# A two-layer graph network: the middle's chunks projected behind their turns, and layer 1's vector work in another order

## The edit

In the middle, TensorE turned chunk c+1 ahead of projecting chunk c; now it turns chunk c and projects it right behind. The last chunk's z goes to `z_tab` in four stores of one tile each, every one behind the scaling of its tile. In layer 1, VectorE makes the one-hot matrix of group g ahead of its wait for the gathered rows, and `hot_t` of group g+1 ahead of the messages of g; both stood behind the messages. At the end of layer 1 the turn of the last group but one goes ahead of the sum of the last.

```diff
--- before.py
+++ after.py
@@ -742,8 +742,8 @@
             if layer == 1:
                 x_part(c0 if fast else 0)
             if fast:
+                turn_lagged(RING - 2, GROUPS - 2, False)
                 sum_lagged(RING - 1, GROUPS - 1, False)
-                turn_lagged(RING - 2, GROUPS - 2, False)
                 turn_lagged(RING - 1, GROUPS - 1, False)
             else:
                 sum_first(RING - 1, GROUPS - 1)
@@ -842,6 +842,9 @@
                     finish((u - LAG1) % RING, g - LAG1)
                 else:
                     dve.drain()
+                if not (first_round(i) and g < 2):
+                    dve.wait_ge(L.agg_ready, g - 1)
+                make_onehot_psum(u % 2, offsets(g))
                 dve.wait_ge(L.rows_in[u], 16 * J * (i + 1))
                 dve.tensor_tensor(js(score[:, 0, :]), js(score[:, 2, :]), rows[:, u, :, D:ROW], ALU.add)
                 dve.tensor_scalar(score[:, 1, :], score[:, 2, :], es_top[:, 0:1], None, ALU.add)
@@ -942,6 +945,8 @@
                 else:
                     if fast:
                         score_edges(i, u, g)
+                    if fast:
+                        make_hot_t(i, u + 1, g + 1)
                     dve.wait_ge(L.summed, g + 1)
                     for q in range(2):
                         js = slice(q * J // 2, (q + 1) * J // 2)
@@ -953,11 +958,8 @@
                         dve.tensor_tensor(z, z, w.unsqueeze(3).to_broadcast([P, J // 2, HEADS, HEAD_D]),
                                           ALU.mult).then_inc(L.msg_ready, 1)
                 if fast and layer == 1:
-                    make_hot_t(i, u + 1, g + 1)
-                    if not (first_round(i) and g < 2):
-                        dve.wait_ge(L.agg_ready, g - 1)
-                    make_onehot_psum(u % 2, offsets(g))
-                elif not (first_round(i) and g == 0):
+                    return
+                if not (first_round(i) and g == 0):
                     finish((u - 1) % RING, g - 1)
             if fast and layer == 1:
                 make_hot_t(0, 0, 0)
@@ -1267,16 +1269,22 @@
             for c in range(CHUNKS):
                 if c + 4 < CHUNKS:
                     load_x(c + 4)
-                sp.wait_ge(l_zc, TILES * (c + 1))
-                sp.sem_inc(passed, 1)
-                sp.dma_start(table_rows(z_tab, c), z_sb[c % 2][0:SUB, :, 0:ROW]).then_inc(l_zout[c % 2], 16)
+                if c == CHUNKS - 1:
+                    for s in range(TILES):
+                        lo = c * CHUNK + s * SUB
+                        sp.wait_ge(l_zc, TILES * c + s + 1)
+                        sp.dma_start(z_tab[lo:lo + SUB, :], z_sb[c % 2][0:SUB, s, 0:ROW]).then_inc(l_zout[c % 2], 16)
+                else:
+                    sp.wait_ge(l_zc, TILES * (c + 1))
+                    sp.sem_inc(passed, 1)
+                    sp.dma_start(table_rows(z_tab, c), z_sb[c % 2][0:SUB, :, 0:ROW]).then_inc(l_zout[c % 2], 16)
                 sp.wait_ge(l_split, c + 1)
                 sp.sem_inc(passed, 1)
                 sp.dma_start(table_rows(ed_parts, c),
                              ed_split[0:SUB, c * TILES:(c + 1) * TILES].rearrange("p s q h -> p s (q h)")).then_inc(
                                  l_eout[c % 2], 16)
             for b in range(2):
-                sp.wait_ge(l_zout[b], 16 * STEPS)
+                sp.wait_ge(l_zout[b], 16 * (STEPS + (TILES - 1) * b))
                 sp.wait_ge(l_eout[b], 16 * STEPS)
             sp.wait_ge(l_tail, 16)
             sp.wait_ge(mode_ready, 1)
@@ -1355,7 +1363,7 @@
                 pool.sem_inc(l_split, 1)
             pool.drain().then_inc(layer1.acc_zero, 1)
             for b in range(2):
-                pool.wait_ge(l_zout[b], 16 * STEPS)
+                pool.wait_ge(l_zout[b], 16 * (STEPS + (TILES - 1) * b))
             for u in range(RING):
                 pool.wait_ge(layer1.idx_in[u], 16)
                 gather(layer1, z_tab, ROW, u)
@@ -1420,11 +1428,9 @@
                         last = pe.matmul(psum[0:SUB, 2 + s, 0:D + 2 * HEADS], node_x[:, k, at], wz[:, k, :],
                                          start=(k == 0), stop=(k == 1))
                     last.then_inc(l_z, 1)
-            turn_nodes(0)
             pe.wait_ge(wz_ready, 1)
             for c in range(CHUNKS):
-                if c + 1 < CHUNKS:
-                    turn_nodes(c + 1)
+                turn_nodes(c)
                 project(c)
 
 
@@ -1732,7 +1738,7 @@
             with dve.Else():
                 dve.wait_ge(layer1.acc_zero, 1)
                 for b in range(2):
-                    dve.wait_ge(l_zout[b], 16 * STEPS)
+                    dve.wait_ge(l_zout[b], 16 * (STEPS + (TILES - 1) * b))
                     dve.wait_ge(l_eout[b], 16 * STEPS)
                 dve.memset(den, 0.0)
                 dve.tensor_copy(iota_ps, iota[:, :])
```

## The program it belongs to

```python
# layer 0
e = edge_attr @ W_edge + b_edge
agg = segment_sum(relu(x[src] + e), dst)
h = relu(((1 + eps) * x + agg) @ W1 + b1) @ W2 + b2
h = relu(batch_norm(h) * gamma + beta)
x = layernorm(x + h)
# layer 1, 4 heads of 64
z = x @ W                        # (nodes, 4, 64)
es, ed = (z * a_src).sum(-1), (z * a_dst).sum(-1)
s = leaky_relu(es[src] + ed[dst]);  s = where(s == 0, -1000, s)
alpha = segment_softmax(s, dst)
x = layernorm(x + segment_sum(alpha[:, :, None] * z[src], dst))
```

## The kernel as it stood

| | us |
|---|---|
| median of 3 runs | 4083.08 |
| the profiled execution: its time / its span | 4083.67 / 4081.8 |
| busy: TensorE / VectorE / ScalarE / GpSimd | 2932.1 / 2657.0 / 737.6 / 3022.2 |
| L408, gathers from z_tab: 1568 of mean 0.954 | 1496.2 |
| L953, layer 1's messages: 392 of mean 1.217 | 461.1 |
| L876, hot_t: 788 of mean 0.366 | 239.3 |
| L912, layer 1's one-hot matrix: 196 of mean 1.209 | 237.0 |

### Its profile

How to read it: one execution, slowest core, us unless ns; L and a number is a source line. 1 busy time by engine, 2 the same in 40 slices (tenths; PEclk the granted TensorE clock), 3 DMA queues, 4 the chain that set the end, 5 groups by cost and what they waited for, 6 DMA issues and landing times.

```text
span 4081.8 us, 51066 instructions
## 1 busy us (share of the span) xinstructions
PE 2932.1 (72%) x12812; PEld 2312.8 (57%) x12813; DVE 2657.0 (65%) x4473; ACT 737.6 (18%) x1302; POOL 3022.2 (74%) x3229
## 2 busy tenths in 40 slices
PE   6778778778788888888866666666666666666665
PEld 5666666666666666666644444445444445454544
DVE  6655666656666666666556666666766777677777
ACT  2222222222222222222420000000101111111112
POOL 7777777777777777777467777777777777777775
PEclk9999999999999999999987777877878887777777
DMA  5555555555555555555365555555555555555554
GB/s 183 161 158 156 157 160 162 160 157 160 161 160 167 160 160 155 166 166 165 106 167 158 158 158 157 161 164 159 162 158 162 162 162 166 159 168 163 163 163 119
DMA packets 321268, 650.03 MB, mean 159 GB/s; under 512 B 149824, under 2 KB 170538, under 8 KB 321226
## 3 DMA queue, kind: packets, MB, share of 16 engines
q0 software_dynamic: 150272, 413.00, 35.7%
q1 hardware_dynamic: 164681, 230.37, 18.6%
q10 hardware_dynamic: 6272, 6.19, 0.5%
HBM read 636.22 MB, written 13.08 MB: 159 GB/s over the span
## 4 chain that ended last, share of the span: by engine, by line
POOL 26%; PE 24%; issue 18%; DVE 16%; DMA 7%; ACT 4%; DVEq 3%; ACTq 0%; POOLq 0%; SPq 0%
POOL rows L408 26%; PE psum L1022 12%; DVE rows L1150 7%; PE psum L683 5%; DMA rows<-in_x,idx 3%; DMA rows<-z_tab,idx 3%; DVE rows L1145 3%; PE psum L1030 3%; ACT rows L1094 2%; DVE hot_t L876 2%; DVE rows L953 2%; PE psum L1039 1%; DVE onehot L912 1%; PE psum L1063 1%; PE psum L1055 1%
## 5 line engine op out<-in xcount | busy, mean ns | idle before, releaser
L408 POOL DMA_INDIRECT rows<-z_tab,idx x1568 | 1496.2, 954 | 479.6 <-issue 461.5
L408 POOL DMA_INDIRECT rows<-in_x,idx x1568 | 1490.8, 951 | 479.9 <-issue 435.3
L683 PE MATMUL psum<-rows,onehot 128*128 128x260 f32 x3136 | 1061.9, 511 | 203.7 <-DVE onehot L912 144.0
L683 PEld LDWEIGHTS psum<-rows,onehot 128*128 128x128 f32 x3136 | 805.6, 263 | 401.7 <-issue 221.8
L1022 PE MATMUL psum<-weights,edge_room 128*128 128x256 f32 x3136 | 778.1, 405 | 11.7 <-issue 9.2
L1145 DVE TENSOR_TENSOR rows<-rows,psum 128x2048 f32<-128x2048 f32 x196 | 448.3, 2287 | 504.5 <-DMA rows<-in_x,idx 498.2
L1030 PE MATMUL psum<-rows,onehot 128*128 128x256 f32 x3136 | 708.8, 379 | 0.0
L1022 PEld LDWEIGHTS psum<-weights,edge_room 128*128 128x128 f32 x3136 | 629.6, 206 | 103.2 <-issue 12.1
L1094 ACT ACTIVATE rows<-rows 128x2048 f32<-128x2048 f32 x196 | 374.4, 1910 | 1480.1 <-DVE rows L1150 1480.1
L1030 PEld LDWEIGHTS psum<-rows,onehot 128*128 128x128 f32 x3136 | 595.8, 190 | 81.0
L1150 DVE TENSOR_TENSOR rows<-rows,psum 128x2048 f32<-128x2048 f32 x196 | 448.3, 2287 | 229.1 <-PE psum L1022 215.2
(11 more groups left out here) (145 smaller groups left out, 1560.7 us busy)
## 6 DMA issues: line engine op xcount, KB each, us to landing
dst_t<-in_dst_jp SPq DMA_DIRECT2D x197, 512.0 KB
edge_room<-in_edge_t SPq DMA_DIRECT2D x196, 512.0 KB, 3.9
rows<-in_x,idx POOLq DMA_INDIRECT x1568, 2.9
rows<-z_tab,idx POOLq DMA_INDIRECT x1568
z_tab<-edge_room SPq DMA_DIRECT2D x14, 455.0 KB, 5.8
idx<-in_src_idx SPq DMA_DIRECT2D x392, 4.0 KB, 1.6
dst_t<-in_x_t SPq DMA_DIRECT2D x14, 448.0 KB, 5.6
rows<-in_x_t SPq DMA_DIRECT2D x14, 448.0 KB, 6.0
```

Of the source, the lines that this page charges most:

```text
L408: nc.gpsimd.indirect_dma_start(rows[0:count, u, j, 0:width], None, table, bass.IndirectOffsetOnAxis(ap=idx[0:count, u, j:j + 1], axis=0)). ...
L683: last = pe.matmul(banks[4 + u % 2][0:WIN, 0:width], onehot[:, u % 2, j, :], rows[:, u, j, 0:width], start=(j == 0), stop=(j == J - 1))
```

## On the chip

Change in run time: +1.6%.

The changed kernel takes 4146.69 us (median of 4 runs, 4145.96 to 4147.02) against 4083.31 us of the kernel before, timed beside it: a ratio of 1.0159 with a 95% interval of 1.0146 to 1.0171. It is 63 us slower. The profiled execution took 4146.76 us; its span is 4144.9 us, 63.1 us longer than the span before.

The account below looks back on a forecast made before the run. Layer 1 was taken as paced by GpSimd's gathers, the middle by TensorE, where the change closes a loop over every chunk. Sum: 48 + 8 - 1 - 12 - 5 = 38 us slower, 4121 us; range 4100 to 4145 us.

Parts of the forecast that it names:

- The loop in the middle: Middle: turn, first scaling and projection of successive chunks wait on each other, 8.8 us a chunk; 48 us longer.
- thirteen loops less 3 us: Middle: 114 us, less 3 for the last two without batch norm; last projection ends near 2121 instead of 2072.8.
- The clock: Middle: TensorE about half idle, its clock 0.79 in layer 1 against 1.0 in the middle; 8 us added.
- Layer 1: Layer 1: sums end 2 to 3 us earlier, removing most of 14.3 us of GpSimd's waits; 12 us gained.
- The end: End of layer 1: the last sum, 3.51 us, starts earlier and the turn is out of the way; 5 us gained.
- The store by tiles: Middle, last chunk's store to z_tab: storing by tiles gives back 1 us.
- The strongest way to the other side: Middle's loop doesn't bind; only gains of layer 1 and the ends remain, about 18 us: 4065 us; faster given 0.09.

## Afterwards

### Why the prediction got the side right and the size wrong

The forecast was 38 us slower, 4121 us, within 4100 to 4145; it came out 63 us slower, 4146.69. The main cause is the middle, the stretch between the layers in which the 14 chunks of nodes are normalised and projected: it went from 76.8 to 142.8 us. The kernel before with the middle's new order alone was 71 us slower, and the changed kernel with that order undone stood at 4079.63 us, a ratio of 0.9996 to before. Three terms of the sum made the size wrong: the clock was priced at 8 us and cost 17 to 19, layer 1 was to give 12 us back and gave none that shows, and the end was to give 5 and gave 0.4.

**The loop in the middle: right, 48 us forecast, 47 to 49 measured.** The prediction said that ScalarE scales chunk c only after the deviation of chunk c+1, that this chunk's turn now stands behind the projection of c, and that the projection of c+1 waits for the first scaling of c: a loop of 8.8 us a chunk at full clock. With the waits filled by transposes that keep the clock up, the chunk took 8.68 us and the middle 48.7 us more than before, of which some 2 us are the transposes' own. That the loop closes through ScalarE's order is shown too: with ScalarE scaling chunk c first, TensorE's new order kept, the middle took 74.6 us. One step of the sum isn't written out: thirteen loops less 3 us, from the first turn at 2003.39 us, end at 2114 us and not at the 2121 us that it gives. The other 6 us are the first chunk's turn and projection ahead of the first loop, 6.7 us in the trace of the changed kernel.

**The clock: the right cause, 8 us forecast, 17 to 19 measured.** In 11 of 13 chunks TensorE waits 4.0 us, and the projection behind the wait starts at a granted clock of 0.50 and takes 5.36 us in place of 3.81 (5.23 to 5.36 in all of them). The 14 projections took 73.0 us in place of 52.4. The prediction gave no working for its 8 us beside the mean clock of layer 1, 0.79; that clock, taken for the 52.4 us of projections, would have made 14 us (an estimate). The mean of layer 1 mixes matmuls of other kinds and waits of other lengths. What counts is where the slow stretch lies: here it is the start of the projection, and that is a link of the loop, so its 1.5 us come back in nearly every chunk. The Trainium skill, TensorE: Matmul & The Clock Gate, "What's actually happening", says that the array falls to 1.2 GHz when idle and is released by activity; the rows agree, 0.50 behind the wait of 4.0 us and 1.00 later in the same projection.

**Layer 1: wrong, 12 us gained forecast, none shown.** The step that failed is that 14.3 us of GpSimd's idle time in 1500 us "are waits for TensorE's sums" and would go. That was a wrong reading of the trace. Over the whole layer 15.9 us were put down to TensorE, in 52 gathers with 0.306 us ahead of each; but ahead of the 1514 others stood 0.305 us too. TensorE's signal happened to fall into the gap that GpSimd leaves between two gathers anyway, so there was no wait to remove. The sums did end sooner, by the median over the groups 12.6 us behind the start of a group's last gather, where it had been 17.1 us. The share put down to TensorE fell to 1.8 us, the share called issue rose from 461.5 to 475.8, and the idle time ahead of a gather stayed at 0.305 us. From the first gather to the last it took 1972.96 us before and 1971.14 after; kernels with layer 1's new order ranged from 1970.9 to 1975.2, those with the old one from 1973.0 to 1977.0, so 1.8 us is not a gain that these runs can show.

**The end: wrong, 5 us gained forecast, 0.4 measured.** The prediction had the turn of the last group but one "out of the way" when it stands ahead of the last sum. It is in the way: it waits until VectorE has added the group before it, 2.7 us behind the last messages. TensorE idles 3.40 us, and the sum behind it ran at a mean clock of 0.58 and took 6.34 us in place of 3.67. With the middle's order undone and the turn put back behind the sum, the kernel took 4075.17 us and the end 26.05 us; with the middle's order undone alone it was 30.2 us, and 31.3 in the kernel before. So the reordering of VectorE's work was worth the 5 us, and the swap of turn and sum gave most of them back. In the Trainium skill, PSUM — Partial Sum Buffer, "Engine vs sequencer instructions", matmuls start in program order; the trace agrees, as the last messages were ready at 4121.27 us and the sum started at 4124.73 behind the turn.

**The store by tiles: about 1 us forecast.** From the last scaling to the first gather it was 4.75 us before and 4.47 after, 0.3 us.

The strongest way to the other side, a loop that doesn't bind, didn't come: TensorE waited for the first scaling in 13 of the 14 chunks. Why the middle took no less than 74 us without the loop stays open. With ScalarE scaling first, its chain has three stores to `z_tab` of 6.8 to 8.5 us in the course of the middle, and none when a chunk takes 10.2 us; what makes them that long isn't shown.

### What to carry to other kernels

When the order of two steps is changed on one engine, write down the order of every other engine beside it and look for a loop that closes over one iteration; its length is the new period, and the cure may lie on the other engine: here one line moved in ScalarE's loop took the middle from 142.8 to 74.6 us. (A second set of buffers for the projections might open the same loop; no run here tried it.) If the loop has a wait of some microseconds ahead of matmuls, price them at the lower clock where they start, not at an average. A wait that the trace puts down to an engine is only worth removing if the idle time before those instructions is longer than before their neighbours (here 0.306 and 0.305 us); and an instruction moved ahead of another takes all of its own waits with it.

### What the runs showed of the hardware that was not expected

More work made the kernel faster: 34 transposes of unused data in each of the 13 waits of the changed kernel's middle, 50.4 us of TensorE's time, took 14 us off, because the 14 projections then took 54.2 us in place of 73.0. And at the end of the kernel the sum of 8 products behind one wait of 3.40 us took 6.34 us in place of 3.67.

The length of the wait alone doesn't tell what the projection behind it costs. The last two chunks of the changed kernel waited 2.70 us each, behind the same turn; one projection took 5.50 us and the other 3.81:

```profile
2125.44 5.50 PE L1428 MATMUL psum<-weights,node_x 128*112 128x264 f32 x16 [2.70 <-ACT edge_room L1491]
2134.52 3.81 PE L1428 MATMUL psum<-weights,node_x 128*112 128x264 f32 x16 [2.70 <-ACT edge_room L1491]
```

The windows of these two projections (stretch, its length, busy time of PE, PEld, DVE, ACT, POOL, then the granted clock, DMA share, GB/s) have the granted clock at 0.80, 0.50 and 0.77 in the three thirds of the first, and at 1.00 through the second:

```profile
2125.44:2127.20 1.76, 1.76 (x6) 1.34 (x7) 0.76 (x3) 1.06 (x3) 0.36 (x2) 0.80 0.00 0
2127.20:2129.00 1.80, 1.80 (x6) 1.24 (x5) 0.00 (x0) 0.00 (x0) 0.88 (x5) 0.50 0.81 235
2129.00:2130.95 1.95, 1.95 (x9) 1.46 (x8) 0.00 (x0) 0.00 (x0) 0.00 (x0) 0.77 0.22 36
2134.52:2138.34 3.82, 3.81 (x16) 2.75 (x16) 0.08 (x1) 2.50 (x6) 1.24 (x6) 1.00 0.42 120
```

Through both waits the granted clock was still 1.00 (2122.74 to 2125.44 us and 2131.82 to 2134.52 us); in the first case it fell only after the projection had begun. What decides between the two isn't shown.
